# Relation layers: groups of at most 19 targets, fills in two blocks, inverses loaded two groups at a time

## The edit

A window has 19 targets in place of 20: a group's sums have 304 columns, the batch's application 152, and groups that span more targets go to the general path. In TensorE's order, four quads of fills stand ahead of the gathered sums and two quads and the spares ahead of the filled sums. The inverse counts are loaded for two groups at a time, each load into a slot of its own semaphore, in place of eight groups at a time.

```diff
--- before.py
+++ after.py
@@ -13,6 +13,7 @@
 BLOCKS = -(-NODES // P)
 NPAD = BLOCKS * P
 WIN = 20
+RWIN = 19
 TILES = -(-EDGES // P)
 GT = 4
 TPAD = 816
@@ -275,12 +276,12 @@
 
         v.link(e, e.scalar_tensor_tensor(t.red[:, 6:7], t.red[:, 3:4], float(HID) ** 0.5, t.red[:, 4:5],
                                          ALU.mult, ALU.add))
-        v.inc(e.tensor_scalar(t.bad[:, 0:1], t.red[:, 0:1], float(WIN - 1), None, ALU.is_gt))
+        v.inc(e.tensor_scalar(t.bad[:, 0:1], t.red[:, 0:1], float(RWIN - 1), None, ALU.is_gt))
         v.inc(e.tensor_scalar(t.bad[:, 1:2], t.red[:, 1:2], 0.0, None, ALU.is_lt))
         v.inc(e.tensor_scalar(t.bad[:, 2:3], t.red[:, 2:3], 0.0, None, ALU.is_le))
         v.inc(e.tensor_scalar(t.bad[:, 3:4], t.red[:, 6:7], F16_TOP / SCALE, None, ALU.is_gt))
         last = t.dloc[0:LAST, TILES - 1:TILES]
-        v.inc(e.tensor_scalar(t.bad[0:LAST, 5:6], last, float(WIN - 1), None, ALU.is_gt))
+        v.inc(e.tensor_scalar(t.bad[0:LAST, 5:6], last, float(RWIN - 1), None, ALU.is_gt))
         v.inc(e.tensor_scalar(t.bad[0:LAST, 6:7], last, 0.0, None, ALU.is_lt))
         e.wait_ge(v.sem, v.n)
         e.sem_inc(s_sq)
@@ -534,13 +535,13 @@
             e.load(regs[0:n], t.gbase[0:1, g0:g0 + n])
             for k in range(n):
                 base = e.snap(regs[k], min_val=0, max_val=NODES - 1)
-                copy(t.windows[:, g0 + k, :], t.inverse[:, bass.ds(base, WIN)]).then_inc(s_win, 1)
+                copy(t.windows[:, g0 + k, :], t.inverse[:, bass.ds(base, RWIN)]).then_inc(s_win, 1)
 
     @block.vector
     def _(e):
         v = Tally(s_seen)
         regs = [e.alloc_register(f"win_v{k}") for k in range(LOAD)]
-        e.scalar_tensor_tensor(t.wgt, t.typf, float(WIN), t.dloc, ALU.mult, ALU.add).then_inc(s_key, 1)
+        e.scalar_tensor_tensor(t.wgt, t.typf, float(RWIN), t.dloc, ALU.mult, ALU.add).then_inc(s_key, 1)
         v.link(e, e.tensor_scalar(t.inverse, t.cnt[0:REL, :], 1.0, None, ALU.max))
         e.reciprocal(t.inverse, t.inverse).then_inc(s_inv, 1)
         e.wait_ge(s_inv, 1)
@@ -1696,7 +1697,7 @@
 
 
 NG = EDGE_TILES // GT
-KEYS = REL * WIN
+KEYS = REL * RWIN
 BATCH = 8
 HALF = BATCH // 2
 TURN = 2 * BATCH
@@ -1751,7 +1752,7 @@
     s_ix, s_ky, s_io, s_r0, s_p0, s_x1, s_on, s_tb, s_sb = (p.sem(n) for n in (
         "sources", "keys", "iota", "rows", "pairs", "x1", "ones", "slot_keys", "spare"))
     s_w = p.sem("weights")
-    s_wi = [p.sem("inverses") for _ in range(2)]
+    s_wi = [p.sem(f"inverses{k}") for k in range(TP)]
     s_got = [p.sem(f"gathered{k}") for k in range(TP)]
     s_pl = [p.sem(f"pulled{k}") for k in range(G_AHEAD)]
     s_pk, s_oh, s_mm, s_ev, s_ot, s_ad = (p.sem(n) for n in ("picked", "onehots", "sums", "means", "outputs", "added"))
@@ -1784,16 +1785,17 @@
             e.dma_start(t.root, d["root"][l]).then_inc(s_w, 16)
             e.dma_start(t.bias, d["bias"][l].rearrange("(o b) -> o b", b=1)).then_inc(s_w, 16)
 
-        def inverses(h, rows, n):
-            e.dma_start(t.winv[h][:, 0:n, :], d["winv"][rows].rearrange("g r w -> g (r w)")
-                        .partition_broadcast(P)).then_inc(s_wi[h], 16)
+        def inverses(j, rows):
+            at = 2 * j % BATCH
+            e.dma_start(t.winv[j // HALF][:, at:at + 2, :], d["winv"][rows].rearrange("g r w -> g (r w)")
+                        .partition_broadcast(P)).then_inc(s_wi[j], 16)
 
         def pull(slot, rows):
             e.dma_start(t.pull[:, slot, :], d["pull"][rows].rearrange("g p n -> p (g n)")).then_inc(s_pl[slot], 16)
 
         weights(0)
-        for h in range(2):
-            inverses(h, slice(h * BATCH, h * BATCH + BATCH), BATCH)
+        for j in range(TP):
+            inverses(j, slice(2 * j, 2 * j + 2))
 
         for j in range(G_AHEAD):
             pull(j, slice(j, j + 1))
@@ -1805,26 +1807,19 @@
                 for j in range(TP):
                     e.wait_ge(s_ga, i * (TP * FILLS) + (l * PAIRS + j + 1) * FILLS)
                     pull(j % G_AHEAD, bass.ds(i * TP + (j + G_AHEAD), 1))
-                    if j == HALF:
-                        e.wait_ge(s_ev, i * TURN + (EV0 + l * NG + BATCH))
-                        inverses(0, bass.ds(i * TURN + TURN, BATCH), BATCH)
-                e.wait_ge(s_ev, i * TURN + (EV0 + l * NG + TURN))
-                inverses(1, bass.ds(i * TURN + (TURN + BATCH), BATCH), BATCH)
-            g0 = (TURNS - 1) * TURN
+                    e.wait_ge(s_ev, i * TURN + (EV0 + l * NG + 2 * j + 2))
+                    inverses(j, bass.ds(i * TURN + (TURN + 2 * j), 2))
             for j in range(TP + RP - G_AHEAD):
                 n = (TURNS - 1) * TP + j
                 e.wait_ge(s_ga, (l * PAIRS + n + 1) * FILLS)
                 pull(j % G_AHEAD, slice(n + G_AHEAD, n + G_AHEAD + 1))
-                if j == HALF:
-                    e.wait_ge(s_ev, EV0 + l * NG + g0 + BATCH)
-                    inverses(0, slice(g0 + TURN, g0 + TURN + BATCH), BATCH)
-                if j == 2 * HALF:
-                    e.wait_ge(s_ev, EV0 + l * NG + g0 + TURN)
-                    inverses(1, slice(g0 + TURN + BATCH, NG), REST - BATCH)
+                if n + TP < PAIRS:
+                    e.wait_ge(s_ev, EV0 + l * NG + 2 * n + 2)
+                    inverses(j % TP, slice(2 * (n + TP), 2 * (n + TP) + 2))
             if not last:
-                for h, g1 in ((0, TURNS * TURN + BATCH), (1, NG)):
-                    e.wait_ge(s_ev, EV0 + l * NG + g1)
-                    inverses(h, slice(h * BATCH, h * BATCH + BATCH), BATCH)
+                for n in range(PAIRS - TP, PAIRS):
+                    e.wait_ge(s_ev, EV0 + l * NG + 2 * n + 2)
+                    inverses(n % TP, slice(2 * (n % TP), 2 * (n % TP) + 2))
                 e.wait_ge(s_ga, (l + 1) * PAIRS * FILLS)
                 for j in range(G_AHEAD):
                     pull(j, slice(j, j + 1))
@@ -1973,17 +1968,18 @@
 
             def pairs_of(turn, h, first, pairs, fills):
                 for j in range(h * HALF, h * HALF + pairs):
+                    if fills:
+                        for c in range(4):
+                            quad(turn, j + 1, c)
                     for tile in range(GT):
-                        if fills:
-                            quad(turn, j + 1, tile)
                         gathered(turn, j, tile)
                     if h and fills:
                         apply(turn, h - 1, BATCH, j % HALF)
+                    if fills:
+                        for c in range(4, 6):
+                            quad(turn, j + 1, c)
+                        spares(j + 1, PIECES * (j - first))
                     for tile in range(SLOT_TILES):
-                        if fills and tile < 2:
-                            quad(turn, j + 1, GT + tile)
-                        elif fills and tile == 2:
-                            spares(j + 1, PIECES * (j - first))
                         filled(turn, j, tile)
 
             if l:
@@ -2142,8 +2138,9 @@
                                    ALU.mult, ALU.mult).then_inc(s_ev, 1)
 
         def means(l, turn, h, pairs, ahead):
-            e.wait_ge(s_wi[h % 2], turn * 16 + 16 * (l * (TURNS + 1) + h // 2 + 1))
             for j in range(h * HALF, h * HALF + pairs):
+                slot = j % TP
+                e.wait_ge(s_wi[slot], turn * 16 + 16 * (l * len(range(slot, PAIRS, TP)) + j // TP + 1))
                 if j < ahead:
                     if (j + 1) % HALF == 0:
                         e.wait_ge(s_pk, turn * 6 + (PICKS * l + 3 * ((j + 1) // HALF) + 3))
```

More of the change, by code:

```diff
@@ L1588, in _ @@
         v.inc(e.tensor_scalar(grid(t.base), odd(t.shif), BLOCKS - 1.5, float(CAP), ALU.is_gt, ALU.mult))
-        v.link(e, e.scalar_tensor_tensor(grid(t.tmp), odd(t.typf), float(WIN), odd(t.dloc), ALU.mult, ALU.add))
+        v.link(e, e.scalar_tensor_tensor(grid(t.tmp), odd(t.typf), float(RWIN), odd(t.dloc), ALU.mult, ALU.add))
         v.inc(e.tensor_scalar(t.slot_key[:, 1, :], t.tmp, 1.0, None, ALU.add))
@@ L1965, in apply @@
                     e.wait_ge(s_ad, turn * TURN + (AD0 + l * NG + (h - 1) * BATCH))
-                n = groups * WIN
+                n = groups * RWIN
                 for r in range(part * REL // PARTS, (part + 1) * REL // PARTS):
@@ L2162, in adds @@
                 base = e.snap(regs[k], min_val=0, max_val=NODES - 1)
-                to = t.acc[:, bass.ds(base, WIN)]
+                to = t.acc[:, bass.ds(base, RWIN)]
                 if k == 0:
@@ L2166, in adds @@
                 e.wait_ge(s_ad, first + (AD0 + k))
-                e.tensor_tensor(to, to, p.psum[:, OUT + h, k * WIN:(k + 1) * WIN], ALU.add).then_inc(s_ad, 1)
+                e.tensor_tensor(to, to, p.psum[:, OUT + h, k * RWIN:(k + 1) * RWIN], ALU.add).then_inc(s_ad, 1)
         def scaling(l):
@@ L2254, in edge_columns @@
     t.all_r, t.all_c = c(TPAD * 32 // 2, F16), c(TPAD * WIN // 2, F16)
-    t.windows = t.all_r[0:REL, :].bitcast(F32)[:, 0:EDGE_TILES // GT * WIN].rearrange("p (g w) -> p g w", w=WIN)
```

(3 more changed lines are left out.)

## The computation

```python
def _fast_rgcn_layer(x, src, tgt, edge_type, W_r, root_r, bias_r):
    N, d = x.shape
    R = W_r.shape[0]
    seg = tgt * R + edge_type
    msg = x[src]
    agg = jax.ops.segment_sum(msg, seg, num_segments=N * R).reshape(N, R, d)
    cnt = jax.ops.segment_sum(jnp.ones_like(edge_type, dtype=x.dtype), seg, num_segments=N * R).reshape(N, R, 1)
    agg = agg / jnp.clip(cnt, 1.0, None)
    out = jnp.einsum('nrd,rdo->no', agg, W_r)
    out = out + x @ root_r + bias_r
    return out
...
for i in range(NUM_LAYERS):      # 3 layers, 16 relations
    x = _fast_rgcn_layer(x, src, tgt, edge_type, W[i], root[i], bias[i])
    if i < NUM_LAYERS - 1:
        x = jax.nn.relu(x)
```

## Where the time went without the edit

| what | value |
|---|---|
| time, median of 3 runs | 3776.68 us (3772.32 to 3780.19) |
| the profiled execution: time, span | 3779.94 us, 3778.2 us |
| TensorE busy | 3096.2 us (82%) |
| VectorE busy | 2243.1 us (59%) |
| ScalarE busy | 1383.9 us (37%) |
| GpSimd busy | 1220.0 us (32%) |
| sums of filled rows (line 1957), 3,939 matmuls | 692.4 us busy |
| sums of gathered rows (line 1944), 2,424 matmuls | 542.9 us busy, 77.1 idle before |
| fills (line 1921), 7,272 matmuls | 532.7 us busy, 25.4 idle before |
| application of weights (line 1968), 2,496 matmuls | 391.0 us busy |
| gathers (line 1861), 1,212 | 1168.2 us busy, 980.1 idle before |

### Profiler output for the unedited kernel

The page is one execution under the profiler, slowest core; times in us unless marked ns, Lnnn a source line. Parts: engine busy times, 40 slices in busy tenths (PEclk is TensorE's granted clock), DMA queues, the critical chain, the costliest instruction groups (busy, mean ns, idle before and its releaser), DMA issues.

```text
span 3778.2 us, 81894 instructions
## 1 busy us (share of the span) xinstructions
PE 3096.2 (82%) x25480; PEld 1695.8 (45%) x25481; DVE 2243.1 (59%) x7982; ACT 1383.9 (37%) x3073; POOL 1220.0 (32%) x1250
## 2 busy tenths in 40 slices
PE   3112666666779999779999998999999989999998
PEld 1111333333346555445555555455555555555555
DVE  6657888888574453335555554555555555555555
ACT  0323777777432231033333333333333333333332
POOL 1001000000000000045555553555555545555554
PEclk9556888888889999989999998999999999999999
DMA  0011000000120101254343434334343443444342
GB/s 23 0 25 45 34 36 35 35 36 34 50 63 15 49 22 55 61 172 125 116 127 112 128 114 127 110 115 128 114 128 111 119 127 111 128 115 127 115 128 81
DMA packets 164629, 320.94 MB, mean 85 GB/s; under 512 B 33105, under 2 KB 127676, under 8 KB 154924
## 3 DMA queue, kind: packets, MB, share of 16 engines
q1 hardware_dynamic: 123532, 231.88, 18.9%
q0 software_dynamic: 40992, 87.70, 9.4%
HBM read 274.51 MB, written 44.96 MB: 85 GB/s over the span
## 4 chain that ended last, share of the span: by engine, by line
PE 52%; DVE 2%; DMA 2%; issue 1%; ACT 0%; SPq 0%; POOL 0%; DVEq 0%; ACTq 0%; POOLq 0%
PE psum L1957 16%; PE psum L1944 12%; PE psum L1921 10%; PE psum L1968 9%; PE psum L1934 2%; PE psum L1928 2%; DMA arena<-pair,arena 1%; DVE arena L2128 1%; DVE arena L2138 1%; PE psum L1895 1%; PE psum L2019 0%; PE psum L1902 0%; DMA arena<-in_gbase 0%; DVE arena L2132 0%; SPq L1778 0%
## 5 line engine op out<-in xcount | busy, mean ns | idle before, releaser
L1861 POOL DMA_INDIRECT arena<-pair,arena x1212 | 1168.2, 964 | 980.1 <-PE psum L1957 487.5
L2138 DVE SCALAR_TENSOR_TENSOR arena<-psum,arena,work 128x320 f32<-128x320 f32 x606 | 329.7, 544 | 812.5 <-PE psum L1957 760.2
L1957 PE MATMUL psum<-arena 128*128 128x320 f16 x3939 | 692.4, 302 | 0.0
L2071 ACT ACTIVATE arena<-psum 128x1024 f16<-128x1024 f32 x303 | 310.0, 1023 | 821.7 <-PE psum L1921 808.3
L1944 PE MATMUL psum<-arena 128*128 128x320 f16 x2424 | 542.9, 307 | 77.1 <-DVE arena L2132 33.5
L1921 PE MATMUL psum<-arena 128*32 128x256 f16 x7272 | 532.7, 285 | 25.4 <-issue 23.9
L2132 DVE TENSOR_SCALAR arena<-arena 128x320 f16<-128x320 f16 x2121 | 498.4, 302 | 0.0
L1091 PE MATMUL psum<-arena,h 128*128 128x512 f16 x1750 | 480.8, 381 | 20.0 <-DMA h<-h 20.0
L1957 PEld LDWEIGHTS psum<-arena 128*128 128x128 f16 x3939 | 311.7, 98 | 217.4 <-issue 64.0
L1921 PEld LDWEIGHTS psum<-arena 128*32 128x32 f16 x7272 | 187.3, 93 | 480.7 <-issue 346.6
L1968 PE MATMUL psum<-arena 128*128 128x160 f32 (+1 forms) x2496 | 391.0, 302 | 0.0
(11 more groups left out here) (258 smaller groups left out, 3402.7 us busy)
## 6 DMA issues: line engine op xcount, KB each, us to landing
work<-winv SPq DMA_DIRECT2D x75, 1280.0 KB
arena<-pull SPq DMA_DIRECT2D x303, 224.0 KB
pull<-rows SPq DMA_DIRECT2D x101, 224.0 KB
arena<-pair,arena POOLq DMA_INDIRECT x1212, 2.6
h<-work SPq DMA_DIRECT2D x12, 640.0 KB, 3.3
h<-h POOLq DMA_DIRECT2D x12, 640.0 KB, 7.4
pair<-arena SPq DMA_DIRECT2D x12, 256.0 KB
x_pad<-arena SPq DMA_DIRECT2D x1, 1600.0 KB, 7.3
```

Source lines behind the costliest of these rows:

```text
L1861: e.indirect_dma_start(out=t.msg[:, j, k].rearrange("p h f -> p (h f)"), out_offset=None, in_=d[f"pair_{l}"].rearrange("n h f -> n (h f)") ...
L1957: m = e.matmul(p.psum[:, 1, 0:KEYS], t.smsg[:, j % 2, tile, half, :], t.soh[:, j % 2, tile, :], start=(tile == 0 and half == 0), stop=(til ...
L2071: e.activation(t.smsg[:, q, 0:4].rearrange("p k h f -> p (k h f)"), p.psum[:, GATHER:GATHER + 2, :].rearrange("p b n -> p (b n)"), ACT.Cop ...
L2138: e.scalar_tensor_tensor(t.agg[h % 2][:, :, k % BATCH, :], p.psum[:, k % 2, 0:KEYS].rearrange("p (r w) -> p r w", r=REL), t.back[:, l:l + ...
```

## Forecast, written ahead of the run

TensorE was taken to bound the relation layers; 0.95 us from switches and 0.2 from width made 1.1 us a pair (340 us over 303 pairs), booked as 290 us, giving 3490 us, 8 times in 10 between 3430 and 3580.

## On the chip

Run time went down by 11.6%.

The changed kernel takes 3339.23 us (median of 8 runs, 3331.80 to 3346.49) against 3776.11 us for the kernel before: the ratio is 0.8843, with a 95% interval of 0.8832 to 0.8855, or 437 us less.

A forecast was written before the change was run, and what follows sets the result against it.

The forecast's parts named there:

- largest term: Relation layers: the order of TensorE's work, with fewer switches between sums and fills, 0.95 us less a pair.
- The loads of inverses: Loads of inverse counts: smaller pieces move the same bytes and were not waited for; no gain was booked.
- The wait of TensorE of 0.50 us ahead of the gathered sums: One TensorE stall before a pair's gathered sums, cited with gathers that would land with little room at 5.7 us a pair.
- The discount: Relation layers: of 1.1 us a pair (340 us), only 0.95 us (290 us) was booked, as gathers would have little room.
- The switches between fills and sums: TensorE's relation layers: each switch to fills and back costs about 0.19 us; seven a pair become two, 0.95 us less.
- The 0.148 us that was taken for a sum: TensorE's relation layers: nine sums in a row take 1.33 us, 0.148 each, used to price switches and width.
- The 16 columns of 320 that each sum loses: TensorE's 21 sums and eight application records a pair: 29 x 5% of 0.148, 0.2 us less a pair.
- TensorE sets the pace, GpSimd's gathers are close behind: Relation layers: TensorE bounds pairs of about 6.8 us; GpSimd's gathers need 4.8 us a pair, then wait for sums.
- The way to slower: General path: one group spanning 20 targets sends everything there, 2,424 tiles alone 5,800 us, over 7,000 in all; slower had 0.04.

## Looking back

### Why the prediction was wrong

The prediction had the right direction and the right largest term, and forecast 290 us where 437 were gained. The main cause of the outcome is the new order of TensorE's work together with the smaller loads of inverses, and the two are worth more together than one by one: with the order alone the kernel took 3578.2 us (198 less than 3776.1), with the smaller loads alone 3685.0 (91 less), with both 3373.3 (403 less, 114 more than the two alone). The width then brings the last 34 us. The order and the width, to which the forecast gave its whole gain, brought 203 us without the smaller loads (3573.6 us).

- *The loads of inverses: "the inverses in smaller pieces move the same bytes and were not waited for."* This is the step that failed. The trace shows no wait for the inverses themselves, but the load of eight groups, 1,280 KB, kept the DMA engines busy for some 7 us; while one such load moved, no packet of a gather did for 4 us, and the rows that GpSimd had been told to gather for the next pair landed late. TensorE's idle time ahead of the gathered sums fell from 77.1 to 5.7 us with the smaller loads alone, and with the new order it was 181.0 us with loads of eight groups and 26.1 with loads of two. The part priced at nothing was worth 91 us alone, 205 beside the order, and 234 beside order and width (3573.6 against 3339.2 us).
- *The wait of TensorE of 0.50 us ahead of the gathered sums, which the prediction itself pointed to,* was read as little room of the gathers, and carried on as a reason to discount 50 us. It was the mark of the cause: it stood 7 us behind a load of inverses, in step with one of 1.49 us behind the load before. The discount had the wrong sign, since the whole change brought these waits down, from 77.1 to 40.9 us.
- *The switches between fills and sums: five of seven go, 0.19 us each, 0.95 us a pair.* Right, a little small. With the smaller loads in place, the order was worth 312 us, 1.03 us for each of 303 pairs (3685.0 to 3373.3 us). The 0.148 us that was taken for a sum had the hand-over to the next fills in it: with the new order and windows of 20, eight sums followed by other work of the full array took 1.09 us, 0.136 each. With this figure the same working (0.60 us from quad to quad, less two sums, less 0.11 us for a quad among quads) gives 0.22 us for a switch and about 1.1 us for five: an estimate, closer to the 1.03 measured.
- *The 16 columns of 320 that each sum loses: 0.2 us a pair, about 60 us.* Too large here. Alone they gave 3 us, within the uncertainty of the measurement; with the smaller loads 47 us, with all else 34 us. The work did shrink as the sum said where nothing stalled: TensorE's busy time went from 3078.7 to 3025.3 us with smaller loads and the old order. Alone it went down by 14 us only, as the waits grew from 77.1 to 86.6 us and the mean granted clock of the layers fell from 0.98 to 0.96. On top of all else busy time fell by 43 us and the waits grew by 15.
- *TensorE sets the pace, GpSimd's gathers are close behind.* Right: gathers went from 118 to 152 in 200 us, and GpSimd, which waited for sums during 61.8 of 200 us, now waits during 9.5.
- *The way to slower, a group of these data that spans 20 targets and sends everything to the general path at over 7,000 us,* did not come about: the changed kernel runs the same 2,424 gathered sums, in 3339.2 us.

How the smaller loads come to 205 us beside the order can be read from two traces, whose spans are 3598.9 us (order alone) and 3376.0 (order and smaller loads), 223 apart: the idle time ahead of the gathered sums differs by 155 us, and TensorE's busy time for the same matmuls by 75 (2822.7 to 2747.6 us). Waits elsewhere differ by 7 us the other way. (The medians are 205 apart; the profiled execution of the order alone was the longest of its four.) The second part is the clock: with the order alone, behind a wait of 2.38 us the eight sums and the application took 3.73 us to the next fills in place of 2.28, at a granted clock of 0.50 for the 2 us in which most of the sums ran; over 1640 us of the layers the mean clock was 0.95 against 0.99, which is some 66 us of full clock (an estimate). The prediction had no term for either part.

On the clock, the Trainium skill, "TensorE: Matmul & The Clock Gate", section "HAM oscillation — how this bites in real kernels", says that a wait for data between bursts of matmuls can send the array back to its slower clock, so that every burst starts slow. This case's trace agrees for some waits: with the new order, the width of 19 and loads of eight groups, the granted clock was 1.00 before a wait of 3.13 us and 0.50 in the 2 us behind it. It does not hold for every wait: behind one of 1.49 us in the kernel before, the clock stayed at 1.00.

On the late gathers, the Trainium skill, "DMA: Bandwidth & Descriptors", section "Queues, rings and completion order", says that each DMA engine takes turns between the queues that have work, and drains a whole packet of one before it goes on to the next. No run here shows such turns, nor what one of the page's packets holds; the trace of the kernel before shows 125 packets of the loads' queue and none of the gathers' in 4 us of a load. With the new order and the width of 19, waits of 197.4 us ahead of the gathered sums, of which the trace puts 139.9 on the gathers' transfers, became 40.9 when only the loads of inverses were made smaller.

What stays open: smaller loads also move the moment at which the one-hot matrices of the fills are asked for, since both stand in one queue. This was not separated from the size of the loads; no trace puts a wait of the fills' matmuls on the transfers of those one-hots.

### What to carry to other kernels

A transfer that nobody waits for is not free: look for waits of other transfers' users that come in step with it, and spread it where they do. Group matmuls of one form: with small loads in place, taking away five switches a pair was worth 1.03 us of a pair's 6.45. And price a faster stretch together with what it will wait for next: the narrower sums were worth 47 us where nothing stalled and nothing where the rows came late.

### What the runs showed of the hardware

Some waits of TensorE of about 2 us cost more than themselves. Behind one of 1.79 us, with the width alone, two sums went from 0.43 to 0.69 us and an application from 1.20 to 1.90, at a granted clock of 0.50 from 2428 to 2431 us; behind one of 1.49 us in the kernel before, the next sums and the next application kept their pace at a granted clock of 1.00:

```profile
2479.00:2481.00 2.00, 2.00 (x20) 0.81 (x21) 1.37 (x7) 0.00 (x0) 1.00 (x2) 1.00 0.19 55
...
2481.07 1.25 PE L1968 MATMUL psum<-arena 128*128 128x160 f32 x8
```

The slow stretch need not begin at once: with the order alone, behind a wait of 2.74 us, the eight sums took their usual 1.26 us and then the application 2.20 in place of 1.25:

```profile
2443.14 1.26 PE L1944 MATMUL psum<-arena 128*128 128x320 f16 x8 [2.74 <-DMA arena<-pair,arena]
2444.23 2.20 PE L1968 MATMUL psum<-arena 128*128 128x160 f32 x8
```

A large load on one DMA queue can hold back gathers on another: while a load of 1,280 KB moved in the kernel before, the engines took 125 of its packets and none of the gathers' for 4 us, though GpSimd had issued gathers just before. With the order and the width new and a load of 1,216 KB it was 82 packets in 3 us, and again none of the gathers'.
